# A symmetrised graph convolution with layer norm: block 1's scaling two pieces later, block 0's root earlier, and a reordered end

**Profile.** The page is one execution under the profiler, slowest core; times in us unless marked ns, Lnnn a source line. Parts: engine busy times, 40 slices in busy tenths (PEclk is TensorE's granted clock), DMA queues, the critical chain, the costliest instruction groups (busy, mean ns, idle before and its releaser), DMA issues.

```text
span 473.5 us, 7548 instructions
## 1 busy us (share of the span) xinstructions
PE 390.8 (83%) x2128; PEld 194.1 (41%) x2128; DVE 397.8 (84%) x1148; ACT 267.6 (57%) x1039; POOL 0.7 (0%) x6
## 2 busy tenths in 40 slices
PE   3945988999698878988798878988798879988870
PEld 2943533554154433553244433553244433553220
DVE  1888999989977999979987999879987999875433
ACT  2956531653557654873557654873557654873544
POOL 0000000000000000000000000000000000000000
PEclk9999999999989999999899999999899998999976
DMA  7999999979999699979999799979999799950011
GB/s 274 410 400 400 395 359 405 400 284 322 406 399 331 255 357 403 400 254 350 397 399 385 259 358 405 397 253 344 400 398 388 261 347 404 399 196 1 0 45 44
DMA packets 58215, 152.54 MB, mean 322 GB/s; under 512 B 6592, under 2 KB 12992, under 8 KB 58048
## 3 DMA queue, kind: packets, MB, share of 16 engines
q1 hardware_dynamic: 55872, 144.20, 80.8%
q10 hardware_dynamic: 2304, 7.87, 4.4%
HBM read 147.85 MB, written 4.19 MB: 321 GB/s over the span
## 4 chain that ended last, share of the span: by engine, by line
DVE 44%; PE 34%; DMA 7%; ACT 7%; issue 6%; SPq 1%; ACTq 0%; DVEq 0%
PE acc L260 19%; DVE K L316 17%; DVE K L309 15%; PE psM L247 12%; DMA L<-in_adj_t_dram 7%; DVE xz L361 6%; ACT K L472 3%; PE psY L270 2%; DVE xs L353 2%; ACT psY L515 1%; ACT psY L489 1%; ACT xz L501 1%; DVE nwt L325 1%; DVE xz L366 1%; ACT xz L522 1%
## 5 line engine op out<-in xcount | busy, mean ns | idle before, releaser
L260 PE MATMUL acc<-K,xs 128*64 128x512 f32 x640 | 185.5, 609 | 11.9 <-issue 9.8
L309 DVE TENSOR_TENSOR K<-K,L 128x1024 f32<-128x1024 f32 (+4 forms) x192 | 173.8, 908 | 8.5 <-DMA L<-in_adj_t_dram 8.0
L316 DVE SCALAR_TENSOR_TENSOR K<-K,A 128x1024 f32<-128x1024 f32 (+4 forms) x192 | 173.6, 907 | 0.0
L260 PE MATMUL acc<-low,xs 128*64 128x512 f32 x384 | 128.0, 637 | 29.5 <-DVE xs L353 29.5
L472 ACT ACTIVATE low<-psM 128x512 f32<-128x512 f32 x192 | 112.6, 595 | 62.4 <-PE psM L247 62.2
L247 PE MATMUL psM<-ident,K 128*128 128x128 f32 x960 | 125.6, 281 | 18.6 <-DVE K L316 17.1
L247 PEld LDWEIGHTS psM<-ident,K 128*128 128x128 f32 x960 | 105.8, 142 | 81.9 <-issue 51.8
L472 ACT ACTIVATE K<-psM 128x128 f32<-128x128 f32 (+2 forms) x96 | 35.8, 381 | 91.1 <-PE psM L247 91.0
L260 PEld LDWEIGHTS acc<-K,xs 128*64 128x64 f32 x640 | 48.4, 137 | 71.3 <-issue 68.4
L260 PEld LDWEIGHTS acc<-low,xs 128*64 128x64 f32 x384 | 33.1, 144 | 93.4 <-issue 55.4
L501 ACT ACTIVATE xz<-xz,shift,rstd 128x64 f32<-128x64 f32 x96 | 41.6, 433 | 0.0
(11 more groups left out here) (45 smaller groups left out, 154.2 us busy)
## 6 DMA issues: line engine op xcount, KB each, us to landing
K<-in_adj_dram SPq DMA_DIRECT2D x40, 448.0 KB, 6.5
L<-in_adj_t_dram SPq DMA_DIRECT2D x40, 448.0 KB, 5.9
K<-in_adj_dram SPq DMA_DIRECT2D x32, 512.0 KB, 6.1
L<-in_adj_t_dram SPq DMA_DIRECT2D x32, 512.0 KB, 5.5
K<-in_adj_dram SPq DMA_DIRECT2D x40, 384.0 KB, 7.6
L<-in_adj_t_dram SPq DMA_DIRECT2D x40, 384.0 KB, 7.5
K<-in_adj_dram SPq DMA_DIRECT2D x40, 320.0 KB, 7.8
L<-in_adj_t_dram SPq DMA_DIRECT2D x40, 320.0 KB, 8.1
```

The lines of the kernel that those rows point to most:

```text
L260: last = nc.tensor.matmul(acc[h * C:(h + 1) * C, m * SQ:(m + 1) * SQ], xs[:, I * S + r, :], moving(I, 2 * m + h, r), start=(I == 0 and r = ...
L309: nc.vector.tensor_tensor(row_piece(p), row_piece(p), ring_piece(b * NP + p), ALU.add).then_inc(sum_done, 1)
L316: nc.vector.scalar_tensor_tensor(row_piece(p), row_piece(p), 1.0, a_piece(p), ALU.mult, ALU.mult, accum_out=part[:, t, k:k + 1]).then_inc( ...
```

**Old kernel.**

- median of 3 runs: 475.28 us (474.3 to 478.28)
- the profiled execution: 475.88 us, span 473.5 us
- busy TensorE, VectorE, ScalarE: 83%, 84%, 57% of the span
- mean granted TensorE clock: 0.97
- the row-sum step of d (line 338), waits for line 472 in 100 to 420 us: 18.2 us in 6 waits, longest 3.1
- the same wait in batch 1, at 98.09 us: 1.54 us
- two small pieces on VectorE (215.70 to 217.59 us): 1.9 us
- all loads: 152.54 MB, mean 322 GB/s, about 400 in most slices

**Task.**

```python
Ws = 0.5 * (W + W.T)                 # W: 2048 x 2048, one per graph
A  = sigmoid(U @ U.T)                # U: 2048 x 16, shared by all graphs
K  = Ws * A
d  = rsqrt(max(K.sum(-1), 1e-12))
y  = w_scale * (K * d[:, None] * d[None, :]) @ x
out = layernorm(x + y)               # over the 64 channels
```

**Change tried.** Four things. The seven steps of block 1's d begin behind piece 18 and not behind piece 16. ScalarE takes block 0's root behind its sixth mirror instead of the eighth, and block 1's behind the ninth instead of the sixth. At the end SyncE issues the store of batch 6 in place of ScalarE, and VectorE, not ScalarE, normalises half 0 of batch 7, right after its rstd. TensorE transposes y's half 0 behind four turns of the second half instead of two.

```diff
--- before.py
+++ after.py
@@ -86,7 +86,7 @@
 
 
     CHAIN = [("scale", I, k) for I in range(S) for k in range(7)]
-    SCALE_AT = {0: (0, 10), 1: (0, 16), 2: (1, 0), 3: (1, 3)}
+    SCALE_AT = {0: (0, 10), 1: (0, 18), 2: (1, 0), 3: (1, 3)}
     RESIDUAL_AT = 16
     NORM_AT = 7
 
@@ -171,6 +171,7 @@
         s_in = sem("s_in")
         x_in = [sem("x_in_even"), sem("x_in_odd")]
         out_done = [sem("out_done_even"), sem("out_done_odd")]
+        last_out = sem("last_out")
         zeros = sem("zeros")
         ident_ready = sem("ident_ready")
         part_zero = sem("part_zero")
@@ -217,14 +218,17 @@
                     if RING_FREE[g]:
                         sp.wait_ge(sum_done, RING_FREE[g])
                     sp.dma_start(ring_piece(g), packed(adj_t, b, p)).then_inc(piece_in[p], 16)
-            for done, count, first, end in ((act_last_done, 1, 0, NT // 2), (last_done, 1, NT // 2, 3 * NT // 4),
-                                            (act_last_done, 2, 3 * NT // 4, NT)):
+            sp.wait_ge(norm_done, B - 1)
+            sp.dma_start(out[B - 2], xz[:, (B - 2) % 3, :, :].rearrange("p t c -> p (t c)")).then_inc(last_out, 16)
+            for done, count, first, end in ((last_done, 1, 0, NT // 2), (last_done, 2, NT // 2, 3 * NT // 4),
+                                            (act_last_done, 1, 3 * NT // 4, NT)):
                 sp.wait_ge(done, count)
                 sp.dma_start(out[B - 1, :, first * C:end * C],
                              xz[:, (B - 1) % 3, first:end, :].rearrange("p t c -> p (t c)")).then_inc(
-                                 out_done[(B - 1) % 2], 16)
-            for b in (B - 2, B - 1):
-                sp.wait_ge(out_done[b % 2], 16 * (b // 2 + 1) + 32 * (b == B - 1))
+                                 last_out, 16)
+            for b in (B - 4, B - 3):
+                sp.wait_ge(out_done[b % 2], 16 * (b // 2 + 1))
+            sp.wait_ge(last_out, 64)
 
         @block.tensor
         def _(pe):
@@ -294,7 +298,7 @@
                     stage(b, I)
             for n, (I, r, m) in enumerate(LAST_TURNS):
                 product(B - 1, I, r, m)
-                if n == 2 * S + 1:
+                if n == 2 * S + 3:
                     transpose_y(B - 1, 0)
             transpose_y(B - 1, 1)
 
@@ -409,11 +413,12 @@
                 for k in range(4):
                     rsqrt_step(k, 1, var[:, cols], zsum[:, cols], rstd[:, cols], cols, rstd_ready, ln_step, 3 * n)
                 dve.wait_ge(rstd_ready, n + 1)
-                nc.vector.tensor_tensor(shift[:, cols], nmean[:, cols], rstd[:, cols], ALU.mult).then_inc(shift_ready, 1)
                 if h:
-                    for t in range(NT // 2, 3 * NT // 4):
-                        last = normalise_tile(B - 1, t)
-                    last.then_inc(last_done, 1)
+                    nc.vector.tensor_tensor(shift[:, cols], nmean[:, cols], rstd[:, cols],
+                                            ALU.mult).then_inc(shift_ready, 1)
+                for t in range(NT // 2, 3 * NT // 4) if h else range(NT // 2):
+                    last = normalise_tile(B - 1, t)
+                last.then_inc(last_done, 1)
 
             def extra(b, p, half):
 
@@ -516,8 +521,8 @@
                                                 bias=nmean[:, t:t + 1], accum_out=zsq[:, t:t + 1])
                 last.then_inc(zsq_ready, 1)
 
-            def last_normalise(h, first, end):
-                act.wait_ge(shift_ready, B - 1 + h)
+            def last_normalise(first, end):
+                act.wait_ge(shift_ready, B - 1)
                 for t in range(first, end):
                     last = nc.scalar.activation(xz[:, (B - 1) % 3, t, :], xz[:, (B - 1) % 3, t, :], ACT.Identity,
                                                 bias=shift[:, t:t + 1], scale=rstd[:, t:t + 1])
@@ -553,7 +558,7 @@
                     mirror(b, 0, J, c)
                     if b >= 2:
                         normalise(b - 2, CHUNK_BASE[0] + n)
-                    if n == 7:
+                    if n == 5:
                         root_of_deg(b, 0)
                 if b:
                     drain_y(b - 1, 1)
@@ -562,7 +567,7 @@
                     mirror(b, 1, J, c)
                     if b >= 2:
                         normalise(b - 2, CHUNK_BASE[1] + n)
-                    if n == 5:
+                    if n == 8:
                         root_of_deg(b, 1)
 
                 for n, (J, c) in enumerate(CHUNKS[2]):
@@ -585,15 +590,13 @@
                 if b + 1 < B:
                     load_x(b + 1)
             root_of_var(B - 2)
-            store(B - 2)
             drain_y(B - 1, 0)
             last_squares(0)
             last_root(0)
-            last_normalise(0, 0, NT // 2)
             drain_y(B - 1, 1)
             last_squares(1)
             last_root(1)
-            last_normalise(1, 3 * NT // 4, NT)
+            last_normalise(3 * NT // 4, NT)
 
         @block.gpsimd
         def _(pool):
```

**After the run.** Faster: a run takes 3.2% less time than it did.

| | before | after |
|---|---|---|
| median | 475.08 us (474.3 to 478.28, 4 runs) | 461.38 us (458.67 to 466.13, 4 runs) |
| profiled execution | 475.88 us, span 473.5 | 458.67 us, span 456.9 |
| granted TensorE clock | 0.97 | 0.985 |
| VectorE busy | 397.8 us, 84% | 399.9 us, 88% |

The new kernel takes 0.968 of the time, 95% interval 0.9606 to 0.9755, which is 459.9 us on the scale of before (475.08 x 0.968). The median stands higher because it holds one execution of 466.13 us that the ratio leaves out.

The account below looks back on a forecast made before the run. In mid-run the loop was taken to go from VectorE to TensorE and back, VectorE's residual held by a row sum's wait. 475.3 - 12.3 (loop) - 4.5 (tail) = 458.5 us, range 455 to 464.

Parts of the forecast that it names:

- the main mechanism: Mid-run on VectorE: the residual no longer stands behind block 1's row sum waiting for ScalarE's mirrors; about 2.1 us earlier.
- the loop's term: Loop: 1.5 us from batch 1, 5 x 2.1 = 10.5 from batches 2 to 6, 0.3 from batch 7; 12.3.
- The price: Block 1's d behind two more small pieces costs 1.9 us; TensorE still starts on its xs 0.3 us earlier.
- The size per batch: Mid-run, batches 2 to 6: the residual starts earlier, giving 2.1 us in each, 10.5 together.
- Batch 1 and batch 7: Loop's first and last: the first waited only 1.5 us and gives that; the last gives 0.3, TensorE pacing it.
- The end: Tail: 2.1 us up to half 0's residual with y ready earlier, 2.4 up to half 1's; 4.5 us.
- The earlier root: Block 0's root, taken earlier by ScalarE in the loop: saves 0.3 us, off the path.
- The other side: Loads near 400 GB/s take VectorE's lead; later d costs TensorE 1.9 us in seven batches: 484 us; slower 0.02.

Follow-up runs that it names:

- the loop's part alone: The kernel before with only block 1's d (behind piece 18) and the two roots changed, the end left old; 467.63 us, ratio 0.975.

**Why the prediction was right.**

Forecast: 475.3 - 12.3 (loop) - 4.5 (end) = 458.5 us, range 455 to 464. Measured: 461.38 us, and 459.9 by the ratio of 0.968. The direction, the range and the main mechanism held; the loop's term was about 2 us too large. The two profiled spans differ by 16.6 us, nearly the 16.8 forecast, but 1.66 of these are luck, as the loop's sum shows.

**The main cause.** VectorE works in program order, and the row sum for block 1's d, which waits for ScalarE's diagonal mirrors, stood in front of the residual, which needs only y. y was ready at 204.19 us and the residual started at 206.41. With the row sum out of its way the residual starts 0.03 us behind y, and a batch in mid-run takes 51.31 in place of 53.26 us. With only block 1's d and the two roots moved in the old kernel the time fell by 12.0 us (479.67 to 467.63), at a step of 51.32 us. With the residual put ahead of the row sum instead, d not delayed and block 1's root behind the fifth mirror, the step is 51.41 us: it is this wait, and not the new place of d, that made the gain in mid-run. TensorE's clock is not the cause: the old kernel's step from 259.67 to 312.94 us is 53.27 us, with a granted clock of 1.00 throughout. The Trainium skill, PSUM — Partial Sum Buffer, section "Engine vs sequencer instructions", says that VectorE's queue is strictly first in, first out; the trace agrees, with 2.91 us of VectorE standing in front of the row sum while y was ready for the last 2.1 of them.

**The price.** That d comes behind two more small pieces was to cost 1.9 us and so leave TensorE 0.3 us to the good. From the residual's start to block 1's xs it is 11.06 us in place of 8.95, 2.1 more, and TensorE waits 1.51 us for it in place of 1.60: 0.1 us to the good. The root of block 1, moved behind the ninth mirror, was to come before VectorE wants it. It does from batch 1 on; in batch 0 VectorE waited 0.79 us for it, 0.56 before.

**The size per batch.** For each batch in mid-run the forecast was 2.1 us, measured 1.95 (53.26 - 51.31). From the residual's start to TensorE's first chunks of the next batch it was 32.16 us (206.41 to 238.57) and is now 32.40 (148.31 to 180.71): the row sum's 0.12 us, which had stood ahead of the residual, now falls behind it, and 0.12 us more was not traced.

**Batch 1 and batch 7.** Batches are counted here by the pieces that VectorE works on; the residual in a batch is that of the batch before. Batch 1 was to give its wait of 1.5 us and gave 1.2 (98.21 to 97.00). The new kernel came into it late: the wait for the root in batch 0 put VectorE 0.23 us behind (59.16 against 58.93), TensorE's first chunks of batch 1 start 0.28 us later (79.34 against 79.06), and y is ready at 96.91 us, 0.27 later than before. VectorE also meets loads of L there, with waits of 0.58 and 0.42 us, but it reaches the residual 0.09 us behind y, so they cost no more than that. Batch 7 was to keep 0.3 us: its residual starts 14.06 us earlier, but TensorE's turns of block 1 only 11.97 earlier (428.94 to 416.97), so batch 7 took 0.5 us back (12.44 us of lead at batch 6's residual, 11.97 at those turns). The step from batch 6 to 7 was 51.67 us, 0.36 longer than the shortest, and 0.26 of that is a wait for a load.

**The loop's sum.** 1.66 us of those 11.97 come from the profiled execution of the old kernel alone, whose step from batch 1 to 2 was 54.93 us and not 53.27, with TensorE at half clock for a while; this part is not the change's. Without it the loop gave 10.3 us where 12.3 were forecast: batch 1 gave 1.2 (forecast 1.5), batches 2 to 6 gave 9.6 (10.5), batch 7 took 0.5 (was to give 0.3). That is the term that was mis-sized. The 12.0 us by the medians do not contradict this: their interval is 8.9 to 15.1.

**The end.** The forecast was 2.1 us up to the residual of batch 7's half 0, from SyncE's store, and 2.4 up to that of half 1, from VectorE's normalising; with the end alone changed, the two stretches became 2.29 and 2.39 us shorter. Before, ScalarE stood 5.08 us until batch 6 was normalised, as it had the store to issue, and copied y's half 0 out at 451.45 us. With the store on SyncE it copies it at 434.99, right behind TensorE's last turn for it, so y's half 0 is transposed by 438.96 us (438.30 + 0.66) and VectorE goes from normalising batch 6 straight to the residual at 439.00. What the later place of these transposes, behind four turns, does by itself was not tested; they end 0.04 us before VectorE comes. The eight tiles that VectorE normalises itself took 1.87 us, against 1.8 forecast, and free ScalarE to copy y's half 1 out in the meantime. 10.3 + 4.7 + 1.66 = 16.7 us, against a difference of 16.6 between the two spans, 473.5 and 456.9.

**The earlier root.** Taking block 0's root earlier was forecast to save 0.3 us, off the path. The size held for one batch only, as VectorE had waited 0.32 to 2.56 us for this root in batches 1 to 7. Off the path it is: with block 0's root put back behind the eighth mirror, VectorE waited 1.17 us for it in a batch, waited 0.65 us less for y, and the shortest step stayed at 51.32 us.

**The other side.** The fear was that loads near 400 GB/s would take back VectorE's lead. They took a little: between 95 and 405 us the waits for L grew from 1.1 us in 3 to 4.1 us in 11. Ten of the eleven fall between TensorE's first chunks of a batch and the residual in it, ahead of y, for which VectorE then still waits 0.9 to 1.9 us in batches 2 to 7, so nothing comes of them. A wait behind the residual, on the way to the next batch's first chunks, does lengthen the step: in the new kernel 51.67 us in place of 51.31, and with only the loop's part in the old kernel 52.01.

```profile
379.92 1.09 DVE L313 TENSOR_TENSOR K<-K,L 128x896 f32<-128x896 f32 x1 [0.26 <-DMA L<-in_adj_t_dram]
317.83 1.23 DVE L309 TENSOR_TENSOR K<-K,L 128x1024 f32<-128x1024 f32 x1 [0.63 <-DMA L<-in_adj_t_dram]
```

The first row is the new kernel's, the second that of the loop's part alone. The mean busy share of the DMA engines from 95 to 405 us is now 0.97, from 0.94. How much shorter a batch could still become before the loads set its length, no run shows.

**What to carry to other kernels.**

In an engine that works in program order, look at each wait for what stands behind it: where the next instruction's input had been ready and the other engine waits for its result, the wait costs about that difference each time (here 2.2 us of a wait of 2.91, worth 1.95), and it can be enough to exchange the two. Delaying the waiting one is worth less than putting the ready one first, as 1.75 us at the end of this kernel showed. What does not delay the next hand-over between the engines is worth nothing when it is taken out: here a wait of 1.17 us for a root came and went without moving the time.

**What was not expected.**

TensorE's clock falls to half behind two of its waits in the loop, in some batches of an execution and not in others. The first is the wait for VectorE's last piece of block 0 in a new batch. Mean granted clock of TensorE in stretches of the kernel before (us, busy us (instructions), clock, busy share of DMA, GB/s), at the first chunks of batch 2 and at those of batch 3:

```profile
130.00:132.00 2.00, 1.59 (x8) 0.65 1.03 402
132.00:134.00 2.00, 2.00 (x6) 0.50 1.04 396
134.00:136.00 2.00, 2.00 (x16) 1.00 1.04 397
185.00:187.00 2.00, 1.69 (x10) 1.00 1.03 399
187.00:189.00 2.00, 2.00 (x15) 1.00 1.04 395
```

Its timeline at the first of the two:

```profile
130.41 1.41 PE L247 MATMUL psM<-ident,K 128*128 128x128 f32 x6 [1.96 <-DVE K L316]
131.75 3.04 PE L260 MATMUL acc<-low,xs 128*64 128x512 f32 x8
```

The first chunks of batch 3 in the new kernel, where the clock stayed at 1.00:

```profile
180.71 0.87 PE L251 MATMUL psM<-ident,K 128*128 128x128 f32 x6 [1.97 <-DVE K L320]
181.52 1.94 PE L264 MATMUL acc<-low,xs 128*64 128x512 f32 x8
```

TensorE had stood for 1.96 us in one and for 1.97 us in the other; one ran at 1.2 GHz for the next turns, the other at 2.4. The fall costs 0.54 + 1.10 = 1.64 us, and the step is 54.93 us in place of 53.27. The Trainium skill, TensorE: Matmul & The Clock Gate, section "What's actually happening", gives the clock two states only, 1.2 and 2.4 GHz. The trace agrees: 0.50 and 1.00, and 0.65 only in a stretch that holds the change. In batches 2 to 7 of the six profiled executions (both kernels and the four variants) there are 24 such waits, of 1.95 to 2.31 us, with a fall behind 5 of them, at most one in an execution and none in the new kernel's; each made its step 1.6 to 1.9 us longer.

The second place is the wait for the xs of block 2 of the batch before. Two batches of the kernel before, one with a fall and one without:

```profile
229.53 5.35 PE L260 MATMUL acc<-low,xs 128*64 128x512 f32 x16 [2.80 <-DVE xs L353]
238.57 0.88 PE L247 MATMUL psM<-ident,K 128*128 128x128 f32 x6 [0.26 <-DVE K L316]
282.79 3.65 PE L260 MATMUL acc<-low,xs 128*64 128x512 f32 x16 [2.80 <-DVE xs L353]
291.84 0.87 PE L247 MATMUL psM<-ident,K 128*128 128x128 f32 x6 [1.96 <-DVE K L316]
```

Here the fall (granted clock 0.50 from 230 to 232 us) costs nothing: the turns take 5.35 us in place of 3.65, the wait for K behind them shrinks from 1.96 to 0.26, and the two steps are 53.26 and 53.27 us. In the three kernels with block 1's d behind piece 16 (the old one, the same with only the end changed, and the new one with the residual put ahead of d's row sum) this wait is 2.6 to 3.2 us in batches 2 to 7, with a fall behind 12 of 18. In the three with d behind piece 18 it is 0.9 to 1.6 us, with a fall behind none of 18. That goes with the mean clock, 0.985 after and 0.97 before, but it is not where the time came from. Only one of these twelve, with turns of 6.63 us, was too long to be hidden, and its step was 54.21 us in place of 53.25.

So executions of one kernel differ by a few us: the new one took 458.67 us at a mean clock of 0.985 and 462.51 at 0.978, while the one with the residual ahead of d's row sum took 457.70 at 0.961, which shows that the mean clock alone does not tell the time. Why the clock falls in one batch and not in the next stays open. A difference of 2 us between two of these kernels is read from their steps rather than from their medians.
